# A convolution kernel on one core: the first image in another order, with its weights no longer halved

**Profile.** How to read it: one execution, slowest core, us unless ns; L and a number is a source line. 1 busy time by engine, 2 the same in 40 slices (tenths; PEclk the granted TensorE clock), 3 DMA queues, 4 the chain that set the end, 5 groups by cost and what they waited for, 6 DMA issues and landing times.

```text
span 421.3 us, 12375 instructions
## 1 busy us (share of the span) xinstructions
PE 402.2 (95%) x5126; PEld 243.5 (58%) x5126; DVE 336.1 (80%) x397; ACT 252.5 (60%) x721; POOL 93.7 (22%) x78
## 2 busy tenths in 40 slices
PE   6699599999999999999999999999999999999995
PEld 2134366544854557444766667444587878665563
DVE  8669987888888888888868888888878888686804
ACT  2226481777547771777637773577717776377970
POOL 3504520133003320033203320033200331033300
PEclk9789699999999999999999999999999999999999
DMA  8941335545476635744465634655356443533105
GB/s 317 404 197 59 108 98 199 180 166 166 139 216 194 227 109 174 267 169 159 160 203 183 213 105 150 229 212 201 129 188 225 159 159 101 203 127 100 53 27 201
DMA packets 24104, 72.40 MB, mean 172 GB/s; under 512 B 2800, under 2 KB 3056, under 8 KB 24048
## 3 DMA queue, kind: packets, MB, share of 16 engines
q1 hardware_dynamic: 24048, 71.61, 49.5%
HBM read 54.82 MB, written 16.78 MB: 170 GB/s over the span
## 4 chain that ended last, share of the span: by engine, by line
PE 86%; DVE 6%; issue 3%; POOL 2%; DMA 1%; ACT 1%; DVEq 0%; SPq 0%; ACTq 0%
PE ps_y L571 47%; PE ps_y L583 15%; PE ps_p L583 12%; PE ps_t L583 12%; DVE yT L432 1%; DMA u_planes<-w_tiles 1%; DVE ps_y L421 1%; DVE pair_sum L442 1%; POOL u_sum L213 1%; DVE v_planes L413 1%; POOL u_planes L219 1%; POOL u_planes L216 0%; DVE v_planes L411 0%; DVE v_planes L403 0%; ACT q_sb L241 0%
## 5 line engine op out<-in xcount | busy, mean ns | idle before, releaser
L571 PE MATMUL ps_y<-v_planes,u_planes 64*64 64x512 f32 x2048 | 261.4, 598 | 5.1 <-DVE ps_y L423 4.0
L571 PEld LDWEIGHTS ps_y<-v_planes,u_planes 64*64 64x64 f32 x2048 | 122.1, 135 | 105.5 <-issue 70.6
L207 POOL TENSOR_TENSOR t1T<-t1T,p1T_sb 128x512 f32<-128x512 f32 x64 | 84.4, 1346 | 295.6 <-DVE box L450 198.7
L583 PE MATMUL ps_p<-box,p_fifth 64*64 64x512 f32 x480 | 128.0, 597 | 4.2 <-DVE box L459 4.2
L302 ACT ACTIVATE t<-xn,p_plus 128x64 f32<-128x64 f32 x512 | 128.2, 335 | 0.0
L583 PE MATMUL ps_t<-t,aT 64*64 64x512 f32 x448 | 118.1, 589 | 0.0
L241 ACT ACTIVATE base<-ps_p 128x512 f32<-128x512 f32 x60 | 35.8, 597 | 92.2 <-PE ps_p L583 92.2
L583 PEld LDWEIGHTS ps_y<-t1T,yT 64*64 64x64 f32 x2048 | 58.0, 133 | 9.1 <-DVE yT L432 5.1
L583 PE MATMUL ps_y<-t1T,yT 64*64 64x128 f32 x2048 | 60.7, 270 | 2.5 <-issue 1.7
L421 DVE TENSOR_TENSOR ps_y<-ps_y,q_sb 128x512 f32<-128x512 f32 x32 | 22.4, 699 | 45.1 <-ACT q_sb L241 45.1
L583 PEld LDWEIGHTS ps_p<-box,p_fifth 64*64 64x64 f32 x480 | 39.3, 134 | 27.4 <-issue 15.5
(11 more groups left out here) (39 smaller groups left out, 106.7 us busy)
## 6 DMA issues: line engine op xcount, KB each, us to landing
xw<-x_conv SPq DMA_DIRECT2D x32, 594.0 KB, 5.2
xn<-x_nat SPq DMA_DIRECT2D x32, 512.0 KB, 4.1
t1T<-x_pix SPq DMA_DIRECT2D x32, 512.0 KB, 6.3
out<-base SPq DMA_DIRECT2D x64, 256.0 KB, 2.4
u_planes<-w_tiles SPq DMA_DIRECT2D x4, 384.0 KB, 5.8
p1T_sb<-p1T SPq DMA_DIRECT2D x1, 128.0 KB, 6.4
p_sb<-p7T SPq DMA_DIRECT2D x1, 64.0 KB, 6.0
p_sb<-p SPq DMA_DIRECT2D x1, 32.0 KB, 6.2
```

The costliest lines, as they stand in the source:

```text
L207: nc.gpsimd.tensor_tensor(part, part, p1T_sb[:, e, :].unsqueeze(1).broadcast_to([P, 4, C]), ALU.mult).then_inc(t1_ready, 1)
L571: last = nc.tensor.matmul(dst[TILE * pair:TILE * pair + TILE, :], u_planes[rows, u % GROUPS, weights, TILE * k:TILE * k + TILE], v_planes[ ...
L583: last = nc.tensor.matmul(dst[cols, 0:data.shape[-1]], weights[rows, cols], data[rows, :], start=start, stop=False, skip_group_check=True)
```

**Old kernel.**

| what | value |
|---|---|
| time, median of 3 runs | 423.63 us (423.4 to 424.42) |
| the profiled execution's own time | 423.14 us |
| its span in the profile | 421.3 us |
| TensorE (PE) busy | 402.2 us, 95% of the span |
| VectorE (DVE) busy | 336.1 us, 80% |
| ScalarE (ACT) busy | 252.5 us, 60% |
| GpSimd (POOL) busy | 93.7 us, 22% |
| mean granted TensorE clock | 0.982 |

**Task.**

```python
def ref(x, p1_w, p7_w, p10_w):            # x: 8 images, 128 channels, 64 x 64, float32; g = 4
    t1 = p1_w * x
    t2 = x + t1
    t5 = unfold(x, 3, 7)                   # 21 shifted copies, padding 1 and 3
    t7 = einsum('oc,nchw->nohw', p7_w, relu(x))
    t8 = unfold(t7, 1, 5, dilation 3 in w) # 5 shifted copies, padding 6
    t10 = einsum('ngihw,goi->ngohw', t2 in 4 groups, p10_w in 4 groups)
    t11 = einsum('nck,nmk->ncm', t1, t5) / sqrt(64 * 64)
    t12 = (x - t8).mean over the 5 copies
    t13 = einsum('ncm,nmk->nck', t11, t10) / sqrt(128 * 21)
    return maximum(t13, t12)
```

**Change tried.** Only the first image, the weights and the seeds are touched. (1) No weight plane is halved any more: ScalarE's copies of them go, and the factor 0.5 sits in the copy to `q_sb` and in both seeds, which become operations with a scalar. VectorE combines the weights of groups 0 and 1, GpSimd those of 2 and 3, each behind a stage of the data planes. (2) For units 0 and 1 VectorE makes the planes that `one_two` reads first, and group 0 is loaded ahead of its weights. TensorE runs `one_two` of units 0 and 1 in a row, then `zero_three(0)`. (3) The p7 products of halves 0 to 3 of image 0 are made in two pairs, later in TensorE's list, the odd ones in the bank of t13. (4) The box sums of quarters 0 and 1 move back in VectorE's list, those of quarters 2 and 3 behind `y_times_t1(0)`; GpSimd's t1 for image 0 waits on data planes rather than on box sums. Each of the three engines' lists is spelled out for the first image, and from the second or third on it is as before.

```diff
         def p7_bank(n, h):
+            if n == 0 and h in (1, 3):
+                return ps_t13
...
+            load_group(0)
             load_weights(0)
-            load_group(0)
+            load_group(1)
             load_weights(1)
-            load_group(1)
             load_weights(2)
+            load_group(2)
             load_weights(3)
             sp.dma_start(p1_sb[:], p1).then_inc(small_loaded, 16)
             sp.dma_start(p7_sb[:], p7T).then_inc(small_loaded, 16)
             sp.dma_start(p1T_sb[:], p1T).then_inc(small_loaded, 16)
-            load_group(2)
-            for n in range(N_IMG):
+            load_natural(0, 0)
+            load_pixels(0, 0, 2)
+            load_group(3)
+            load_pixels(0, 2, 4)
+            load_natural(0, 1)
+            load_group(4)
+            load_natural(0, 2)
+            load_group(5)
+            load_natural(0, 3)
+            load_group(6)
+            for n in range(1, N_IMG):
...
-                pool.wait_ge(half_ready, 2 * g + 1)
+                pool.wait_ge(u_later, U_STEPS * (g - 2) + 1)
                 nc.gpsimd.tensor_tensor(u_planes[:, g, U_1, :], u_sum[:, g, :], u_planes[:, g, U_2, :],
                                         ALU.add).then_inc(u_later, 1)
-                pool.wait_ge(u_later, U_STEPS * (g - 1) + 2)
+                pool.wait_ge(u_later, U_STEPS * (g - 2) + 2)
                 nc.gpsimd.tensor_tensor(u_planes[:, g, U_2, :], u_sum[:, g, :], u_planes[:, g, U_2, :],
                                         ALU.subtract).then_inc(u_later, 1)
-            for g in range(1, GROUPS):
-                weights(g)
+            pool.wait_ge(v_ready, 6)
+            weights(2)
+            pool.wait_ge(v_ready, 9)
+            weights(3)
             pool.wait_ge(small_loaded, SMALL)
             nc.gpsimd.tensor_scalar_add(p1_plus[:], p1_sb[:], 1.0).then_inc(p1_plus_ready, 1)
-            for n in range(N_IMG):
-
-                pool.wait_ge(box_steps, BOX_STEPS * (4 * n + 1) + 2)
+            for q in range(8):
+                pool.wait_ge(v_ready, 9 + 3 * (q // 2))
+                t1_part(0, q)
+            for n in range(1, N_IMG):
+                pool.wait_ge(box_steps, BOX_STEPS * (4 * n + 1) + (2 if n > 1 else 0))
                 for q in range(3):
                     t1_part(n, q)
-                pool.wait_ge(box_steps, BOX_STEPS * (4 * n + 2) + 1)
+                pool.wait_ge(box_steps, BOX_STEPS * (4 * n + 2) + (1 if n > 1 else 0))
...
-            def half_weights(g):
-                act.wait_ge(w_loaded[g], 16)
-                copy(u_planes[:, g, U_2, :], u_planes[:, g, U_2, :], 0.5).then_inc(half_ready, 1)
-
-            def half_sums(g):
-                act.wait_ge(u_later, U_STEPS * (g - 1) + 1)
-                copy(u_sum[:, g, :], u_sum[:, g, :], 0.5).then_inc(half_ready, 1)
-
             def copy_two(u):
                 act.wait_ge(pq_done, u + 1)
                 wait(act, seeded, 2 * u)
-                copy(q_sb[:], ps_y[u % SETS][1][:]).then_inc(q_copied, 1)
+                copy(q_sb[:], ps_y[u % SETS][1][:], 0.5).then_inc(q_copied, 1)
             def relu(n, f):
                 if n < 0:
                     return
                 i = 8 * n + h
                 act.wait_ge(xn_loaded[h // 2], 16 * (n + 1))
-                act.wait_ge(p7_bank_set, 1)
-                if n < LAST or h < 3:
-                    wait(act, base_ready, i)
+                act.wait_ge(p7_bank_set, WARM)
+                if n == 0 and h < 5:
+                    wait(act, base_ready, h - 1)
+                elif n < LAST or h < 3:
+                    act.wait_ge(base_ready, i)
                 elif h < 5:
                     act.wait_ge(y_turned, 2 * (UNITS - 2))
                 elif h == 5:
                 wait(act, aT_ready, n)
                 copy(a_part[:], a_banks(n)[0][:, 0:P], SCALE).then_inc(a_part_ready, 1)
-            half_weights(0)
-            for g in range(1, GROUPS):
-                half_weights(g)
-                half_sums(g)
+            copy_two(0)
+            copy_two(1)
             act.wait_ge(small_loaded, SMALL)
             copy(p7_fifth[:], p7_sb[:], FIFTH).then_inc(p7_scaled, 1)
-            for n in range(N_IMG):
+            relu(0, 0)
+            seed_x(0, 0)
+            seed_x(0, 1)
+            copy_two(2)
+            relu(0, 1)
+            t2_half(0, 0)
+            copy_two(3)
+            relu(0, 2)
+            t2_half(0, 1)
+            for n in range(1, N_IMG):
                 u = GROUPS * n
+                if n == 1:
+                    base_half(0, 0)
+                    seed_x(0, 2)
+                    base_half(0, 1)
+                    seed_x(0, 3)
+                    copy_two(4)
+                    relu(0, 3)
+                    t2_half(0, 2)
+                    base_half(0, 2)
+                    seed_x(0, 4)
+                    base_half(0, 3)
+                    t2_half(0, 3)
+                    relu(1, 0)
+                    first_part_of_a(0)
+                    base_half(0, 4)
+                    seed_x(0, 5)
+                    base_half(0, 5)
+                    seed_x(0, 6)
+                    copy_two(5)
+                    t2_half(0, 4)
+                    t2_half(0, 5)
...
             def weights(g):
                 dve.wait_ge(w_loaded[g], 16)
                 nc.vector.tensor_tensor(u_sum[:, g, :], u_planes[:, g, U_0, :], u_planes[:, g, U_3, :],
                                         ALU.add).then_inc(u_steps, 1)
-                dve.wait_ge(half_ready, g + 1)
-                dve.wait_ge(u_steps, 1)
-                nc.vector.scalar_tensor_tensor(
-                    out=u_planes[:, g, U_1, :], in0=u_sum[:, g, :], scalar=0.5, in1=u_planes[:, g, U_2, :],
-                    op0=ALU.mult, op1=ALU.add).then_inc(u_steps, 1)
-                dve.wait_ge(u_steps, 2)
-                nc.vector.scalar_tensor_tensor(
-                    out=u_planes[:, g, U_2, :], in0=u_sum[:, g, :], scalar=0.5, in1=u_planes[:, g, U_2, :],
-                    op0=ALU.mult, op1=ALU.subtract).then_inc(u_steps, 1)
+                dve.wait_ge(u_steps, U_STEPS * g + 1)
+                nc.vector.tensor_tensor(u_planes[:, g, U_1, :], u_sum[:, g, :], u_planes[:, g, U_2, :],
+                                        ALU.add).then_inc(u_steps, 1)
+                dve.wait_ge(u_steps, U_STEPS * g + 2)
+                nc.vector.tensor_tensor(u_planes[:, g, U_2, :], u_sum[:, g, :], u_planes[:, g, U_2, :],
+                                        ALU.subtract).then_inc(u_steps, 1)
+            def early_planes(u):
+                planes_load(u)
+                if u == 0:
+                    nc.vector.tensor_tensor(v_planes[:, u, V_2], xw[:, u, 1, :, 0:PAIRS], xw[:, u, 0, :, 1:PAIRS + 1],
+                                            ALU.subtract).then_inc(early_ready, 1)
+                else:
+                    second = xw[:, u, 0, :, 1:PAIRS + 1].unsqueeze(1).broadcast_to([P, 2, BLOCKS_PAD, PAIRS])
+                    nc.vector.tensor_tensor(v_planes[:, u, V_0:V_2 + 1], xw[:, u, :, :, 0:PAIRS], second,
+                                            ALU.subtract).then_inc(early_ready, 1)
+                nc.vector.tensor_tensor(v_planes[:, u, V_1], xw[:, u, 1, :, 0:PAIRS], xw[:, u, 0, :, 1:PAIRS + 1],
+                                        ALU.add).then_inc(early_ready, 1)
+            def early_planes_rest():
+                nc.vector.tensor_tensor(v_planes[:, 0, V_0], xw[:, 0, 0, :, 0:PAIRS], xw[:, 0, 0, :, 1:PAIRS + 1],
+                                        ALU.subtract).then_inc(v_ready, 1)
+                for u in range(2):
+                    nc.vector.tensor_tensor(v_planes[:, u, V_3], xw[:, u, 1, :, 1:PAIRS + 1], xw[:, u, 1, :, 0:PAIRS],
+                                            ALU.subtract).then_inc(v_ready, 2 + u)
...
-                nc.vector.tensor_tensor(two[:], one[:], q_sb[:], ALU.add).then_inc(seeded, 1)
+                nc.vector.scalar_tensor_tensor(out=two[:], in0=one[:], scalar=0.5, in1=q_sb[:], op0=ALU.mult,
+                                               op1=ALU.add).then_inc(seeded, 1)
                 dve.wait_ge(seeded, 2 * u + 1)
-                nc.vector.tensor_tensor(one[:], one[:], q_sb[:], ALU.subtract).then_inc(seeded, 1)
+                nc.vector.scalar_tensor_tensor(out=one[:], in0=one[:], scalar=0.5, in1=q_sb[:], op0=ALU.mult,
+                                               op1=ALU.subtract).then_inc(seeded, 1)
...
+            early_planes(0)
             weights(0)
-            planes_low(0)
-            planes_high(0)
-
-            planes_low(1)
-            planes_high(1)
+            early_planes(1)
+            weights(1)
+            early_planes_rest()
             seeds(0)
             planes_low(2)
             planes_high(2)
             seeds(1)
-            box_sums(0, 0)
             turn_y(0)
+            box_pairs(0, 0)
             planes_low(3)
             planes_high(3)
```

(168 more changed lines are left out.)

**Outcome.** Faster: a run takes 2.6% less time than it did.

The changed kernel takes 413.1 us (median of 4 runs, 411.89 to 413.58), beside 424.02 us for the kernel before in the same comparison: a ratio of 0.9736, 95% interval 0.9707 to 0.9766, so 10.9 us less. The profiled execution has a span of 409.9 us, 11.4 us less than before, and a mean granted clock of 1.00.

A forecast was written before the change was run, and what follows sets the result against it. TensorE was taken to bound the kernel except in the first image; there the product of y and t1 would start 14 us earlier, less 2 us for small waits or lower clock: 12 us gained, 411.6 us predicted, range 408.0 to 416.5.

The forecast's parts named there:

- The kernel is bound by TensorE except in the first image: Whole kernel: TensorE busy 402.2 of 421.3 us, but only 48.14 of the first 60; later images and tail unchanged.
- 336 matmul records stand ahead of the product in either list: TensorE's list before the first product of y and t1: 336 records before and after, worth 36.1 us at full pace.
- First products at 7.2 us: Start of TensorE's work: about 1 us earlier, as only two planes and the weights stand ahead.
- A wait of 2 to 3 us for the first seeds stays: TensorE, first image: 2 to 3 us of the 3.96 us wait stay, as VectorE must first make unit 1's weights and planes.
- the forecast of 45.8 us for its start: First image's product of y and t1: 7.2 + 36.1 + 2.5 = 45.8 us with no lost clock, 14 us earlier.
- The wait for box sums goes: TensorE, first image: the 4.22 us wait disappears, as the box sums have some 10 us more room.
- The clock is part of the gain: First image: lower-clock work delays the product; after the first wait 32 records took 6.51 us instead of 3.44.
- 2 us are lost for small waits or a lower clock: 2 us taken off for lower clock behind the remaining gap, or small VectorE waits behind the product.
- 14 and 12 had been forecast: Gain of 14 us at the first product's start, less 2 us of losses: 12 us in sum.
- The seeds with a scalar cost no more: Seeds in scalar form: should cost no more than the 0.7 us they take.
- The way to the other side: VectorE lags at seeds of units 2 to 5, clock 0.66 for 20 us (7 us more): 426 us; slower, chance 0.03.

**Why the prediction was right, and which of its steps missed.**

The main cause of the 10.9 us is that in the first image TensorE had waited for VectorE and ScalarE, twice for some 4 us (3.96 us for the first seeds, 4.22 us for box sums), and had worked at a lower granted clock behind both waits; the new lists take both away. The product of y and t1 of the first image starts at 59.74 us before and at 45.59 after, and the runs give these shares of that. With the halvings of the weights taken out of ScalarE's list and nothing else changed, the kernel took 417.78 us, and the product started 5.0 us earlier. This is about half of the gain. The rest came only with the reordering of VectorE, ScalarE, GpSimd and TensorE together; the parts of it that were tried on the old lists brought 1.4 us at most. It needs the room in VectorE's list: with the box sums of quarter 2 put back ahead of the product in the changed kernel, and nothing else, it took 418.45 us, a wait of 4.81 us for VectorE's last transposes was back, and the clock fell to 0.66 behind it. How the remaining gain splits among the order of the first planes, the first two units in a row and the p7 products in pairs was not tried one by one.

Point by point:

- *The kernel is bound by TensorE except in the first image, and the gain is what it loses there.* Right. From the second to the last such product the kernels take 289.6 us before and 289.2 after (397.59 - 107.98 and 386.35 - 97.14).
- *336 matmul records stand ahead of the product in either list, 36.1 us at full pace.* Held: the first 224 took 25.75 us, of which 24.1 are the pace.
- *First products at 7.2 us, about 1 us earlier.* They start at 7.59 us, 0.5 us earlier than in the profile before. Three runs with the first products of the kernel before started them between 7.44 and 7.58 us, so no gain is shown here.
- *A wait of 2 to 3 us for the first seeds stays.* This step missed. The seeds of unit 0 were done at 14.63 us, 0.6 us before TensorE was through with products 1 and 2 of the first two units (15.22 us), and the timeline counts no wait. VectorE's weights and planes for unit 1 fitted under TensorE's work. The 1.9 us that were lost all the same (45.59 - 7.59 - 36.1) are small: some 0.3 us in each of three places where the second half of a product waits for the first half of the same unit with nothing in between, about 0.4 us for the planes of unit 3, which took 2.42 and 1.82 us beside GpSimd's products, and for the seeds of unit 2 behind them, and 0.4 us ahead of the product. So the forecast of 45.8 us for its start met 45.59 partly by luck: first products 0.4 us later than forecast and 0.6 us less lost behind them cancel.
- *The wait for box sums goes.* Right, and not for want of one early step: with the last step of quarter 1's box sums moved ahead alone, the kernel before took 422.57 us, 1 us less. In the changed kernel TensorE also asks for the p7 products later; what that alone brings was not tried.
- *The clock is part of the gain.* Right. With matmuls filled into the two waits of the kernel before, so that the granted clock stayed at 1.00 and no other engine's list was touched, the product started 3.1 to 3.4 us earlier. At the end nothing of it was left with 16 short matmuls (424.59 us) and 2.7 us with 8 long ones (420.85 us), as gaps of TensorE further on had grown. In the changed kernel no stretch is below 1.00.
- *2 us are lost for small waits or a lower clock.* Right in kind, too small: 3.3 us between the first and the second product, of which 0.98 is a wait for ScalarE, not for VectorE, 0.59 a gap that nothing released, and none is the clock. By the profiles 14.15 us at the first product became 11.4 at the end, where 14 and 12 had been forecast; the time was 413.1 us, and the forecast 411.6.
- *The seeds with a scalar cost no more.* Right: 698 ns for one, 699 before.
- *The way to the other side: VectorE lags at the seeds of units 2 to 5, and the clock falls.* It did not come. The seeds of unit 2 held TensorE up for about 0.25 us, those of the others not at all.

**What to carry to other kernels.**

Read a wait twice: once for its length and once for the clock behind it. Here 4 us of idle time were followed by 32 records in 6.51 us instead of 3.44, and filling the wait with products whose results nobody uses gave that part back. The price is not fixed: behind this wait 112 records took 15.04 us, in another run with the same wait (4.04 us) 13.76 us, and with the wait filled 12.25 us.

Where one engine is without idle time through a stretch, moving one of its steps within it mostly moves the wait (422.57 us for one step of VectorE). Taking work out of the stretch shortens it, if the engines that feed or follow it go along: with the box sums of quarter 2 behind the product and the other lists mostly as before the kernel took 420.46 us, with all lists rewritten 413.1.

Compare two kernels by the time at which the same milestone starts, stage by stage; the end alone had hidden 3.4 us that the filling brought.

**What the runs showed of the hardware.**

- **Gaps that nothing releases stand at fixed places of the instruction stream, and the supply of instructions ends them.** Inside the product of y and t1, whose 256 records run at 28 ns each, TensorE stood still up to 1.90 us with no releaser. The places moved by 32 records with 32 added ahead and by 16 with 16 added, and their sum went from 1.7 to 4.9 and 3.6 us. The traces show more. Count TensorE's instructions in order, weight loads, matmuls and semaphore instructions, 10,461 in the kernel before: of the 42 such gaps of over 0.15 us in the ten traces, the 0.59 us of the changed kernel among them, every one stands at remainder 193 or 194 of a division by 256. And every one ends 1.20 to 1.60 us after a packet of 16,384 bytes had landed on this queue of the page:

```profile
q8 instruction: 41, 0.67, 0.7%
```

So TensorE waited for its instructions there. Why most blocks cost nothing and some up to 1.90 us was not tried. The Trainium skill, "Runtime: NRT & Kernel Launch", section "Instruction fetch mechanics", says that an engine's instructions are refilled in blocks of 16 KiB of 256 instructions and that crossing a block is mostly hidden. The traces here agree with the size of the block and show up to 1.90 us that was not hidden.
- **VectorE and GpSimd slow each other on operations with two operands in SBUF.** In the kernel before a plane of 576 elements took 0.75 us alone and 1.82 beside GpSimd's t1:

```profile
33.23 0.75 DVE L413 TENSOR_TENSOR v_planes<-xw 128x576 f32<-128x576 f32 x1
...
42.06 1.82 DVE L413 TENSOR_TENSOR v_planes<-xw 128x576 f32<-128x576 f32 x1
```

A box sum took 1.22 us alone and 2.18 beside it; the seeds, which read PSUM, stayed at 0.70. Two of GpSimd's t1 products took 2.51 us undisturbed and up to 4.56 beside such operations. The Trainium skill, "SBUF — State Buffer", section "Who interferes with whom", says that a VectorE instruction with two inputs in SBUF contends with a GpSimd instruction that reads SBUF, over a shared port pair that is locked exclusively; the trace agrees, with about 1 us added to one operation. A new gate for GpSimd's work moved this cost from planes to box sums, and the kernel took 416.21 us in place of 417.62, where a gain of 4 us was expected.
- **The clock fell also behind a wait of 1.24 us ahead of a product and a gap of 1.90 us within it:** it was granted at 0.66 from 55 to 60 us, in the kernel of 420.46 us with the box sums late and the other lists mostly as before.
